# Recurrence whose projected inputs are seeded into PSUM by VectorE

### What does this kernel compute?

```python
t = _to_tokens(x)
t = t + attn(_ln_t(t), ...)
t = t + ffn(_ln_t(t), W, V, gamma, beta)

def ffn(x, W, V, gamma, beta):
    Wx = jnp.einsum('bti,hi->bth', x, W)
    flat = Wx.reshape(B * T, H)
    Wx = ((flat - flat.mean(0)) * rsqrt(flat.var(0) + 1e-5) * gamma + beta).reshape(B, T, H)
    def step(yt, wx_t):
        yt = jax.nn.sigmoid(wx_t + yt @ V.T)
        return (yt, yt)
    _, ys = jax.lax.scan(step, zeros, swapaxes(Wx, 0, 1))
    return swapaxes(ys, 0, 1)
```

### What does the change do?

- The product with W is taken with the centred weight `wc` straight from the tokens, beside the variance, and the inverse root is multiplied in afterwards (`project2`). The result stays in SBUF as `ul`, laid out by half, step, group and chunk; the batch statistics are read from it.
- Scale and shift are applied by VectorE, which writes the scaled inputs of one or three steps at a time into PSUM (`seed`). Matmuls on other data open all eight banks once beforehand (`prime`). A step is then one product with V per half, added to what stands in PSUM, and the first step of the first sweep is the sigmoid alone.
- Small operations of the batch statistics are merged. The carried state between the sweeps, the residual of the last step and the output's store are done by halves. The loops over groups 4 to 7 and over steps are unrolled.

```diff
 NC = N // L
-UNROLL = 5
-BANKS = (0, 1, 2, 3, 1)
+BLOCKS = ((0, 1), (1, 4), (4, 7), (7, 10))
...
+        SLOT = HALF
+        PRIMED = 3 * SLOT
+        PRIME_ORDER = (3, 7, 0, 4, 1, 5, 6, 2)
+        LAST_STEP_ADDS = L + 1
...
         NORM_BANKS = (6, 7)
-        LAST_BANKS = {G - 3: NORM_BANKS, G - 2: (6, 1), G - 1: (2, 3)}
+        LAST_BANKS = {G - 2: (0, 1), G - 1: (2, 3)}
+
+        def step_slot(h, s):
+
+            bank, o = (3, 0) if s == 0 else ((s - 1) // 3, SLOT * ((s - 1) % 3))
+            return ps[:, 4 * h + bank, o:o + SLOT]
+
+        def block_of(s):
+
+            return next(n for n, (lo, hi) in enumerate(BLOCKS) if lo <= s < hi)
+
+        def y_half(h, s):
+
+            return yb[:, s, 4 * h:4 * h + 4, :].rearrange("p g c -> p (g c)")
...
+                for h in range(2):
+                    sp.wait_ge(added, LAST_STEP_ADDS * (sums - 1) + L + h)
+                    for g in range(4 * h, 4 * h + 4, OUT_G):
+                        sp.dma_start(out[g:g + OUT_G].rearrange("g p n -> p g n"),
+                                     outs[:, g:g + OUT_G, :]).then_inc(out_done, 16)
...
-                    nc.scalar.activation(rs2, ps[:, banks[1], 0:N], ACT.Ln, bias=c_("eps")).then_inc(ln2_ready, 1)
+                    if g > 0:
+                        act.wait_ge(u2_ready, g)
+                    nc.scalar.activation(rs2, ps[:, banks[0], 0:N], ACT.Ln, bias=c_("eps")).then_inc(ln2_ready, 1)
...
-            for g in range(1, 4):
+            for g in range(1, G):
                 weights(g, g % 2)
-            with act.Fori(2, PAIRS) as i:
-                for par in range(2):
-                    weights(2 * i + par, par)
...
             nc.scalar.preload_act_table_set("sigmoid_and_others")
-            act.wait_ge(wsc_ready, 1)
-            act.wait_ge(bn_c, 8)
-
-            def steps(base, count):
-                with act.Fori(0, count // UNROLL) as i:
-                    for k, bank in enumerate(BANKS):
-                        s = UNROLL * i + k
-                        for h in range(2):
-                            act.wait_ge(pre[h], base + s + 1)
-                            nc.scalar.activation(
-                                yb[:, bass.ds(s + 1, 1), 4 * h:4 * h + 4, :].rearrange("p o g c -> p (o g c)"),
-                                ps[:, 4 * h + bank, 0:HALF], ACT.Sigmoid, bias=shf).then_inc(y_ok[h], 1)
-
-            steps(0, L)
-            act.wait_ge(cmp_c, 3)
-            steps(L, L)
+
+            def step(h, s):
+                nc.scalar.activation(y_half(h, s + 1), step_slot(h, s), ACT.Sigmoid).then_inc(y_ok[h], 1)
+
+            def steps(base):
+
+                for s in range(L):
+                    for h in range(2):
+                        act.wait_ge(pre[h], base + s)
+                        step(h, s)
+
+            for h in range(2):
+                act.wait_ge(seeded[h], 1)
+                step(h, 0)
+            for s in range(1, L):
+                for h in range(2):
+                    act.wait_ge(pre[h], s)
+                    step(h, s)
+            act.wait_ge(cmp_c, 1)
+            steps(L)
...
-            def norm2(g, banks=NORM_BANKS):
+            def project2(g, banks=NORM_BANKS):
+                dve.wait_ge(wx_done, g + 1)
                 dve.wait_ge(rs2_ready, g + 1)
-                nc.vector.tensor_tensor(at(xl2, g).rearrange("p (s c) -> p s c", s=L),
-                                        ps[:, banks[0], 0:N].rearrange("p (c s) -> p s c", s=L),
-                                        rs2.rearrange("p (c s) -> p s c", s=L), ALU.mult).then_inc(xl2_ready, 1)
-
-            def stats(g, banks=NORM_BANKS):
-                dve.wait_ge(wx_done, g + 1)
-                nc.vector.bn_stats(at(stat, g), ps[:, banks[1], 0:N]).then_inc(stat_ready, 1)
+                nc.vector.tensor_tensor(ul[:, g // 4, :, g % 4, :],
+                                        ps[:, banks[1], 0:N].rearrange("p (c s) -> p s c", s=L),
+                                        rs2.rearrange("p (c s) -> p s c", s=L), ALU.mult).then_inc(u2_ready, 1)
+
+            def stats(g):
+                dve.wait_ge(u2_ready, g + 1)
+                nc.vector.bn_stats(stat[:, g, :], ul[:, g // 4, :, g % 4, :]).then_inc(stat_ready, 1)
...
-            for g in range(4):
+            for g in range(G):
                 attend(g, g % 2)
-            with dve.Fori(2, PAIRS) as i:
-                for par in range(2):
-                    attend(2 * i + par, par)
...
+            dve.wait_ge(stat_ready, G)
             blink(nc.vector.bn_aggr(mv, stat[:, :, :].rearrange("p g s -> p (g s)")))
 
-            blink(nc.vector.tensor_tensor(m2, mv[:, 0:1], mv[:, 0:1], ALU.mult))
-            nc.vector.tensor_copy(mm[:, 0:1], mv[:, 0:1])
-            blink(nc.vector.tensor_tensor(mm[:, 1:2], mv[:, 1:2], m2, ALU.add))
+            blink(nc.vector.scalar_tensor_tensor(out=mv[:, 1:2], in0=mv[:, 0:1], scalar=mv[:, 0:1], in1=mv[:, 1:2],
+                                                 op0=ALU.mult, op1=ALU.add))
+            nc.vector.memset(yb[:, 0, :, :], 0.0)
             dve.wait_ge(bn_pe, 1)
-            nc.vector.tensor_copy(tot, ps[:, 5, 0:2]).then_inc(cmp_c, 1)
-            dve.wait_ge(cmp_c, 1)
-            nc.vector.tensor_tensor(m2, tot[:, 0:1], tot[:, 0:1], ALU.mult).then_inc(cmp_c, 1)
-            dve.wait_ge(cmp_c, 2)
-            blink(nc.vector.tensor_tensor(vv, tot[:, 1:2], m2, ALU.subtract))
+            nc.vector.tensor_copy(tot, ps[:, 2, 0:2]).then_inc(bn_pe, 1)
+            dve.wait_ge(bn_pe, 2)
+            blink(nc.vector.scalar_tensor_tensor(out=nvar, in0=tot[:, 0:1], scalar=tot[:, 0:1], in1=tot[:, 1:2],
+                                                 op0=ALU.mult, op1=ALU.subtract))
             dve.wait_ge(bn_act, 2)
             blink(nc.vector.tensor_tensor(scl, rsv, c_("gamma"), ALU.mult))
-            blink(nc.vector.tensor_scalar(diag[:, :], c_("ident"), scl, None, ALU.mult))
-            blink(nc.vector.tensor_tensor(msc, tot[:, 0:1], scl, ALU.mult))
-            blink(nc.vector.tensor_tensor(shf, c_("beta"), msc, ALU.subtract))
-            nc.vector.memset(yb[:, 0, :, :], 0.0).then_inc(start_ok, 1)
-            dve.wait_ge(bn_pe, 2)
-            nc.vector.tensor_copy(wsc[:, :], ps[:, 6, 0:P]).then_inc(wsc_ready, 1)
-
-            def chain(base):
-
+            blink(nc.vector.scalar_tensor_tensor(out=nshf, in0=tot[:, 0:1], scalar=scl, in1=c_("beta"),
+                                                 op0=ALU.mult, op1=ALU.subtract))
+
+            def seed(h, n):
+
+                lo, hi = BLOCKS[n]
+                bank = 4 * h + (3, 0, 1, 2)[n]
+                nc.vector.tensor_scalar(ps[:, bank, 0:SLOT * (hi - lo)],
+                                        ul[:, h, lo:hi, :, :].rearrange("p s g c -> p (s g c)"),
+                                        scl, nshf, ALU.mult, ALU.subtract).then_inc(seeded[h], 1)
+
+            def chain(h, base):
+
+                dve.wait_ge(y_ok[h], base)
+                nc.vector.tensor_copy(yb[:, 0, 4 * h:4 * h + 4, 1:NC],
+                                      yb[:, L, 4 * h:4 * h + 4, 0:NC - 1]).then_inc(start_ok[h], 1)
+
+            for n in range(len(BLOCKS)):
                 for h in range(2):
-                    dve.wait_ge(y_ok[h], base + CREDIT)
-                nc.vector.tensor_copy(yb[:, 0, :, 1:NC], yb[:, L, :, 0:NC - 1]).then_inc(start_ok, 1)
-
-            chain(L)
+                    dve.wait_ge(primed, 1 + PRIME_ORDER.index(4 * h + (3, 0, 1, 2)[n]))
+                    seed(h, n)
+            for n in range(len(BLOCKS) - 1):
+                for h in range(2):
+                    dve.wait_ge(y_ok[h], BLOCKS[n][1])
+                    seed(h, n)
+            for h in range(2):
+                chain(h, L)
             nc.vector.tensor_copy(ys, yb[:, L, :, :]).then_inc(cmp_c, 1)
-
-            def add_residual():
-
-                with dve.Fori(0, L // UNROLL) as i:
-                    for k in range(UNROLL):
-                        j = UNROLL * i + k
-                        for h in range(2):
-                            dve.wait_ge(y_ok[h], L + j + 1 + CREDIT)
-                        nc.vector.tensor_tensor(by_step(outs, j), by_step(t0, j),
-                                                yb[:, bass.ds(j + 1, 1), :, :].rearrange("p o g c -> p (o g c)"),
-                                                ALU.add).then_inc(added, 1)
-
-            add_residual()
-
...
+            for h in range(2):
+                seed(h, len(BLOCKS) - 1)
+
+            def add_residual(base):
+
+                for j in range(L - 1):
+                    for h in range(2):
+                        dve.wait_ge(y_ok[h], base + j + 1)
+                    nc.vector.tensor_tensor(by_step(outs, j), by_step(t0, j),
+                                            yb[:, j + 1, :, :].rearrange("p g c -> p (g c)"),
+                                            ALU.add).then_inc(added, 1)
+                for h in range(2):
```

(183 more changed lines are left out.)

3 lines of the change are left out of this document (removed).

### Where does the old version spend its time?

One profiled execution on the slowest core, in us unless ns is written; L12 is line 12 of the kernel. 1 busy time (PEld: TensorE's weight loads), 2 busy tenths in 40 slices (PEclk: granted clock), 3 DMA queues, 4 the chain that ended last, 5 costly groups with the idle time before them and its releaser, 6 DMA issues.

```text
span 254.5 us, 4008 instructions
## 1 busy us (share of the span) xinstructions
PE 208.8 (82%) x1186; PEld 106.4 (42%) x1186; DVE 151.2 (59%) x284; ACT 170.8 (67%) x307; POOL 27.5 (11%) x44
## 2 busy tenths in 40 slices
PE   0786998998998979597999899999996853898950
PEld 0552543643643535132243333333332312887840
DVE  0317639929929924968595959595959545001560
ACT  3027299499489597979899898989897222254540
POOL 6000000170050060331010101010100000000000
PEclk9998899999999999998899999999999995699995
DMA  6920010095996092689315333433000000000006
GB/s 194 359 69 0 10 58 0 3 296 184 295 295 191 3 329 74 209 259 261 69 50 149 105 91 85 117 100 96 0 0 0 0 0 0 0 3 0 0 12 250
DMA packets 26881, 26.81 MB, mean 105 GB/s; under 512 B 1550, under 2 KB 25806, under 8 KB 26740
## 3 DMA queue, kind: packets, MB, share of 16 engines
q1 hardware_dynamic: 26868, 26.64, 35.3%
HBM read 14.74 MB, written 11.88 MB: 105 GB/s over the span
## 4 chain that ended last, share of the span: by engine, by line
PE 37%; DVE 21%; ACT 18%; issue 9%; DMA 6%; SPq 4%; POOL 2%; DVEq 0%; ACTq 0%; POOLq 0%
DVE arena L679 6%; PE ps L1044 5%; DVE arena L597 5%; PE ps L1049 5%; ACT arena L456 5%; ACT arena L463 4%; PE ps L929 3%; DMA cst<-consts 3%; PE ps L855 3%; PE ps L831 3%; PE ps L841 3%; SPq L261 2%; ACT arena L388 2%; PE ps L867 2%; PE ps L975 2%
## 5 line engine op out<-in xcount | busy, mean ns | idle before, releaser
L456 ACT ACTIVATE arena<-ps 128x800 f32<-128x800 f32 (+1 forms) x56 | 44.4, 795 | 9.0 <-PE ps L929 7.2
L463 ACT ACTIVATE arena<-arena 128x800 f32<-128x800 f32 (+1 forms) x56 | 46.3, 829 | 0.0
L929 PE MATMUL ps<-qa,ka 128*128 128x400 bf16 (+1 forms) x128 | 35.7, 342 | 4.8 <-ACT arena L456 2.9
L929 PE MATMUL ps<-qb,kb 96*128 96x400 bf16 (+1 forms) x128 | 35.6, 340 | 0.0
L670 DVE TENSOR_TENSOR psum<-arena 128x400 f32<-128x400 f32 x32 | 19.6, 612 | 14.9 <-ACT arena L463 14.9
L532 ACT ACTIVATE yb<-ps,small 128x160 f32 x40 | 13.9, 391 | 15.6 <-PE ps L1049 15.5
L670 DVE TENSOR_TENSOR psum<-psum,arena 128x400 f32<-128x400 f32 x32 | 19.5, 609 | 7.8 <-ACT arena L463 6.7
L929 PEld LDWEIGHTS ps<-qa,ka 128*128 128x128 bf16 (+1 forms) x128 | 10.4, 97 | 29.1 <-ACT arena L456 14.4
L962 PE MATMUL ps<-arena,vb 128*32 128x400 f32 x192 | 21.5, 523 | 0.6 <-issue 0.6
L679 DVE RECIPROCAL arena<-ps 128x400 f32<-128x400 f32 x8 | 21.2, 2651 | 1.1 <-PE ps L946 1.1
L855 PE MATMUL ps<-arena,cst 128*128 128x400 f32 x32 | 14.5, 577 | 6.0 <-DVE arena L597 6.0
(11 more groups left out here) (138 smaller groups left out, 362.2 us busy)
## 6 DMA issues: line engine op xcount, KB each, us to landing
dka<-arena SPq DMA_DIRECT2D x16, 200.0 KB, 3.1
dqa<-arena SPq DMA_DIRECT2D x16, 200.0 KB, 3.2
ka<-dka SPq DMA_DIRECT2D x8, 400.0 KB
qa<-dqa SPq DMA_DIRECT2D x8, 400.0 KB
arena<-x_tok SPq DMA_DIRECT2D x4, 400.0 KB
t<-x SPq DMA_DIRECT2D x1, 1600.0 KB, 11.8
dkb<-arena SPq DMA_DIRECT2D x8, 200.0 KB, 3.4
dqb<-arena SPq DMA_DIRECT2D x8, 200.0 KB, 4.6
```

What stands on the lines that cost most here:

```text
L456: nc.scalar.activation(prob[par][:, lo:hi, :], ps[:, o:o + hi - lo, 0:N], ACT.Exp, scale=2.0).then_inc(e1_done, 1)
L463: nc.scalar.activation(p, p, ACT.Exp).then_inc(p_ready, 1)
L929: last = mm_(ps[row:row + keys, bank, 0:N], kk[par][0:rows, b, o:o + keys], qq[par][0:rows, b, :], start=first, stop=not first, skip_group ...
```

### What were the times without the change?

| what | value |
|---|---|
| median of three runs | 257.06 us (254.72 to 257.39) |
| profiled execution, its own time | 256.84 us |
| its span | 254.5 us |
| busy PE, ScalarE (ACT), VectorE (DVE) | 208.8, 170.8, 151.2 us |
| sigmoid of half a step, mean | 0.391 us, 40 of them |
| matmuls with wsc and with V, busy | 15.7 and 16.7 us |
| first sweep's first matmul starts | 217.33 us |
| last sigmoid of the second sweep ends | 245.95 us (245.58 + 0.37) |
| output DMAs issued from | 247.01 us |
| granted clock, 217.3 to 221.0 us | 0.50 of full |
| granted clock, 232.0 to 246.0 us | 1.00 of full |

### What was predicted before the run?

Bound taken: one chain of the last group's second normalisation, batch statistics and twenty dependent steps. Head 4.6, steps 7.1 and store 0.4 us sum to 12.1 at full clock; 10 expected with mixed clocks, giving 247.0 us (243.5 to 250.5).

### What happened to the run time?

Change in run time: -5.4%.

The changed kernel takes 240.09 us (median of four executions, 239.05 to 242.59), the kernel before 256.75 us on the same chip (also of four; the 257.06 in the table above is the median of the first three). The ratio is 0.9461, its 95% interval 0.9405 to 0.9517. That is outside the predicted range of 243.5 to 250.5 us, on the fast side. The profiled execution of the changed kernel took 240.21 us, its span is 238.4 us; that of before 256.84 and 254.5 us.

The account below looks back on a forecast made before the run.

Parts of the forecast that it names:

- The step that failed: Attention ahead of the last normalisation: stays bound by ScalarE, so priming matmuls and unrolled loops cost little; no gain priced.
- The term of the second matmul: Recurrence: one matmul per half makes steps 1.0 us instead of 1.21; nineteen steps against 26.1 us save 7.1 us.
- latency: Recurrence steps after the change: matmul start to sigmoid 0.52, sigmoid 0.39, two handovers of about 0.05; 1.0 us a round.
- The clock: Recurrence: TensorE busy 0.54 of 1.0; rounds about 1.3 us at the low clock, saving 6.4; a mixture, 10, expected.
- The terms of the head: Path ahead of the steps: input projection off it, small operations merged, second step's matmuls earlier; 4.6 us saved together.
- The product with W off the path: Ahead of the steps: the input projection leaves the path, saving 1.20 us.
- The merged small operations: Ahead of the steps: merging small operations saves about 0.4 us.
- From the scale to the second step: After the scale: second step's matmuls start near 216.85 instead of 219.83, saving 3.0 us.
- four seeds: Between scale and second step: VectorE's four seeds take roughly 1.2 us, estimated from its rows of similar size.
- The earlier store: End of the kernel: splitting the last addition brings the store 0.4 us forward.
- the sum from the last reciprocal on: Head, steps and store together: 12.1 us saved at the full clock, 10 expected with a mixture of clocks.

### Why was the prediction wrong?

The prediction gave 247.0 us; the kernel took 240.09. Its direction was right, and the sum of what it priced came near what those stretches measured; what it put at nothing, the attention, moved by 4.4 us and took the time out of its range.

**The main cause of the measured gain** is the recurrence and the path into it: from the last reciprocal on, the traces of before and after differ by 1.18 + 2.54 + 5.97 + 0.91 = 10.6 us of 16.1. The largest single piece of it is the written-out loops of the steps: the kernel before, with only these changed, went from its second step to the last sigmoid 3.6 us faster, about 0.5 of it by the clock. The seeding and the single matmul are worth about a third of the 10.6 us at most: with two matmuls in every step and nothing seeded, the changed kernel took 242.95 us (241.34 to 244.15), 2.9 more than with seeds, and from aggregation to last sigmoid 3.4 more in its trace, part of that at the low clock. Another 4.4 us come from the attention, up to its last reciprocal, and 1.1 from the time ahead of its first one, which varied from 113.4 to 116.7 us between executions, also where the program there was the same.

**The step that failed** is "Priming matmuls and unrolled loops cost little, since the attention part before stays bound by ScalarE", which priced the attention at nothing. It was bound by a ring of waits through three engines. The mean-square matmul of one group's second normalisation used the bank of another group's product with W, so it waited for that group's statistics. These stood on VectorE behind a reciprocal of 2.65 us. TensorE's matmuls ran in the program's order, so the scores of the next unit came late and ScalarE's exponentials after them. The chain of waits had it openly: reciprocal at 178.22, statistics at 180.78, mean square at 181.45, scores at 182.36, each group again. The changed kernel reads its statistics from SBUF and takes the mean square into the bank of the centring. With that one wait put back, the time from the first to the seventh reciprocal went from 71.68 to 74.59 us (before: 74.35) and the kernel to 243.57 us. From the third to the seventh it was 51.02 with the wait, 48.11 without, 50.51 before, and two further kernels with the attention of before took 50.50 and 50.75, two with that of the changed one 48.08 each. With a second such wait put back, in the tail, the distance of the last two reciprocals went from 8.95 to 10.62 us (before: 10.66). With the attention's loops unrolled alone, nothing moved (ratio 0.999, reciprocals 12.69 us apart against 12.63); whether the gain needs the unrolling as well as the wait's removal was not tried. The busy shares hid this: from 120 to 185 us ScalarE was busy for 58.29 and TensorE for 62.51 of 65 us before, and without the ring for 60.70 and 64.74. A wait of about 0.6 us a group is small beside such shares, yet it set the period.

The Trainium skill bears on the ring, in "TensorE: Matmul & The Clock Gate", section "Architectural detail: the array is 16× 32×32, not 1× 128×128": VectorE's and ScalarE's queues are strictly first in, first out. By that rule the statistics could not pass the reciprocal, and the traces agree: in the kernel before the reciprocal runs from 178.22 to 180.87 and the statistics begin at 180.78, overlapping by less than 0.1 us.

**The term of the second matmul** (7.1 us from the second step to the last sigmoid) was near the measured 5.97, but for a reason half right. The prediction took all of the old 1.21 us a step for TensorE's multiplying. With both matmuls kept and only the loops of five steps written out, a step took 1.09 us: 0.12 us a step had gone into loops whose operand addresses change with the counter, and another 0.4 us into each turn of the loop. That stretch fell from 26.10 to 22.50 us, of which about 0.5 is an earlier return of the clock. With two matmuls in the changed kernel, so with fixed addresses and without seeds, the stretch took 23.09 us, against 20.13 with seeds. Of these 3.0 us, 1.7 are the second matmul (19 times 0.09); most of the rest is a longer time at the low clock. The larger share of the gain is thus the written-out loops, for which the prediction had no term. What is left of a step is latency, 1.00 us as predicted, with some luck in the parts: 0.52 us of matmul, 0.31 of sigmoid where 0.39 had been taken, and 0.16 of handovers where 0.1 had.

**The clock** cost less than the 2.1 us that the prediction took off its sum. TensorE was to be little over half busy (0.54 of each us) and so partly at the low clock; the profile has it busy for 0.81 of each us (216 to 219 us). The granted clock was at 0.50 (1.2 GHz) from 212.0 to 214.8 us only, and at 1.00 (2.4 GHz) from 215.6 to the end of the steps. Four steps took 5.05 us (210.61 to 215.66) instead of 4.0, a loss of 1.05 us in all. That this kernel holds the full clock in its steps is shown. The priming matmuls between the statistics and the seeds may have helped: in the kernel with two matmuls a step, which has none, the clock was at 0.50 from 209 to 215 us. They were not taken out by themselves.

**The terms of the head.** The product with W off the path was put at 1.20 us and measured 1.18. The merged small operations were put at 0.4 and measured 0.60 (from aggregation to scale 2.78 us before, 2.18 after). From the scale to the second step a gain of 3.0 us was expected and 1.94 measured (2.6 to the first half's matmul, at 209.93): four seeds took 2.17 us where 1.2 had been estimated. They write 1280 columns together, and at the rate of VectorE's additions of 400 columns (0.57 us each) that alone is 1.8 us, so the estimate was too low for its own rows. Most of what was gained on this path is not the seeding: with two matmuls a step and the scaled weight gone, the distance from aggregation to second step was 5.28 us, against 7.38 before and 4.84 with seeds (4.16 to the first half). The earlier store was put at 0.4; the first output DMA was issued 0.21 us after the last sigmoid instead of 1.08, and the end came 0.91 us earlier.

So the sum from the last reciprocal on, 12.1 us at the full clock and 10 after the deduction, came near the measured 10.6, partly by luck: the path into the second step was put 1.1 us too high, and the clock's loss 1.1 us too high as well. The whole miss beyond that is the attention, and a start that was quicker by 1.1 us.

### What carries over to other kernels?

When a change gives an intermediate result another home, list every wait that ends with it, also those in stages that the change isn't about, and look for them in the chain of waits of one full period of the steady state. An engine 90% busy is not thereby the bound. A period that repeats within 0.01 us and a chain that passes through the same wait each time were the signs of the ring here; putting the one wait back was the proof. Before a whole gain is given to fewer instructions, compare the old step with the sum of its instructions; what exceeds it (here 0.12 of 1.21 us, and 0.4 us at each turn of the loop) may be had by writing the loop out, without the new algorithm.

### What did the runs show of the hardware?

- Steps in a loop whose operand addresses change with its counter were slower than the same ones with fixed addresses: at the full clock the four instructions of the product with V took 0.67 us instead of 0.54. The four before them, whose address changes too, took 0.54 in both, so it is not a price for every such instruction; which part of the address handling costs it stays open.
- A sigmoid of 128 x 160 from PSUM took 0.391 us with a bias column read from SBUF, and 0.305 us without it. With fixed addresses and the bias kept it was 0.390 to 0.391 too, so the addresses didn't make the difference; the bias and the place within the bank were not taken apart.
- Seeds of PSUM by VectorE are added to by later matmuls that don't start a group, once other matmuls have opened the banks. The Trainium skill, in "PSUM — Partial Sum Buffer", section "The four PSUM rules", says that VectorE's writes neither set nor clear the bits that decide between adding and overwriting, and that such a matmul adds where an earlier matmul left the bit set. The changed kernel relies on that, with eight priming matmuls that took 1.78 us together and lay beside the chain, not on it.
- The time to the first reciprocal was 113.4 to 116.7 us, also between executions of the same program up to there (116.50, 113.48, 113.43). The clock between 22 and 28 us differed as well: 0.72 in the executions of before and changed, 0.91 and 1.00 in the two fastest here. But one with 1.00 took 115.10 us, so that is not the whole of it, and the rest stays open.
